# Embedding pairs and a three-layer tower: other chunks of pairs, layer 2 by tile, no filler matmuls

### What does this kernel compute?

```python
ids: (512, 39); tbl_f: (rows_f, 64); dense_ctx: (512, 16)
e = stack([tbl_f[ids[:, f]] for f in range(39)], axis=1)   # 512 x 39 x 64
s = sum(e, axis=-1)                                        # 512 x 39
z = s[:, ROW] * s[:, COL]                                  # 741 pairs, ROW < COL
h = concatenate([z, dense_ctx], axis=1)                    # 512 x 757
h = maximum(h @ W_top1 + b_top1, 0)                        # W_top1 757 x 512
h = maximum(h @ W_top2 + b_top2, 0)                        # W_top2 512 x 256
y = h @ W_top3                                             # 256 x 1
```

### Which lines change?

There are again six chunks of pairs, put together otherwise: the pairs with the last three big fields form a chunk of their own. The sums are copied out three times, after groups 3, 5 and 7. Each chunk with big fields, except one half of the mixed and of the late chunk, is picked by tiles of 128 examples in place of 256. The big sums are turned by tile, and in two parts for the last tile. `layer2` of a tile follows its own picks, always in the same bank, with b_top2 added by a matmul with a row of ones. The tables are loaded with one transfer for each half of a group, in another order among the loads. All `keep_clock` matmuls are gone. On VectorE `mask_picked(3)` now stands ahead of `sum_rows(4, 0)`, and `mask_picked(4)` and `(5)` directly follow the splits of their own groups.

```diff
-RANGES = [(0, 256), (256, 384), (384, 512)]
-FINISH = [(0, 256), (256, 512)]
-SNAP_AFTER = [3, 5, 6, 7]
-PICKS = [(0, 0, 256), (0, 256, 512), (1, 0, 256), (2, 256, 512), (3, 0, 256), (2, 0, 256), (4, 0, 256),
-         (3, 256, 384), (1, 256, 384), (3, 384, 512), (1, 384, 512), (5, 0, 256), (4, 256, 512), (5, 256, 512)]
-PIECES = [2, 2, 1, 2, 2, 2, 2, 2]
+SNAP_AFTER = [3, 5, 7]
+LATE = 3
+EARLY_SB, MID_SS, LAST_SS, MIXED, LATE_B = 1, 2, 3, 4, 5
+PICKS = [(0, 0, 256), (0, 256, 512), (EARLY_SB, 0, 128), (MID_SS, 0, 256), (MID_SS, 256, 512), (EARLY_SB, 128, 256),
+         (LAST_SS, 0, 256), (MIXED, 0, 256), (LATE_B, 0, 256), (LAST_SS, 256, 512),
+         (EARLY_SB, 256, 384), (MIXED, 256, 384), (LATE_B, 256, 384),
+         (EARLY_SB, 384, 512), (MIXED, 384, 512), (LATE_B, 384, 512)]
+FINISH = [(0, 256), (256, 384), (384, 512)]
+TURNS = [(0, 2), (1, 5), (2, None), (3, None), (3, None)]
...
+    with_b = bb + sb[0]
+    rest_ss = ss[1][P:] + ss[2]
+    rest_sb = with_b[P:] + sb[1] + sb[2]
+    chunks = [ss[0], with_b[:P], ss[1][:P], rest_ss[:P], rest_ss[P:] + rest_sb, late]
+    needs = [0, 0, 1, 2, 2, 2]
...
-                    for f in fields_of(g, h):
-                        for q in range(PIECES[g]):
-                            a, b = ((col0[f] * PIECES[g] + (q + e) * cols[f]) * D // PIECES[g] for e in (0, 1))
-                            sp.dma_start(table[:, a:b], tables[:, a:b]).then_inc(table_in[g][h], 16)
+                    fields = fields_of(g, h)
+                    a, b = col0[fields[0]] * D, col0[fields[-1] + 1] * D
+                    sp.dma_start(table[:, a:b], tables[:, a:b]).then_inc(table_in[g][h], 16)
...
+            load_table(3)
+            sp.dma_start(select[:, :, :, :], select_c).then_inc(select_in, 16)
+            load_w1(0)
+            load_dense(0)
+            load_table(4)
+            load_w1(EARLY_SB)
+            load_table(5)
+            load_w1(MID_SS)
+            load_table(6)
+            load_table(7)
+            load_w1(LAST_SS)
...
-                nc.vector.tensor_tensor(h2[:, t, :], L2_BANKS[t][:, 0:N2], tail[:, 0, :], ALU.add).then_inc(h2_made, 1)
-                dve.wait_ge(h2_made, t + 1)
-                nc.vector.scalar_tensor_tensor(h2_w3[:, t, :], h2[:, t, :], 0.0, tail[:, 1, :], ALU.max, ALU.mult,
+                nc.vector.scalar_tensor_tensor(h2_w3[:, t, :], PICK[:, 0:N2], 0.0, w3_all[:, :], ALU.max, ALU.mult,
                                                accum_out=y[:, t:t + 1]).then_inc(y_made, 1)
...
+            mask_picked(3)
             sum_rows(4, 0)
-            mask_picked(3)
+            multiply(0)
+            multiply(1)
             sum_rows(4, 1)
...
-            def keep_clock(stage, n):
...
+            def bias_layer2(t):
+                if t == 0:
+                    pe.wait_ge(b2_in, 16)
+                    pe.wait_ge(ones_made, 1)
+                    pe.wait_ge(masked_made, NG)
+                else:
+                    pe.wait_ge(y_made, t)
+                nc.tensor.matmul(PICK[:, 0:N2], ones_row[:, :], b2_row[:, :], start=True, stop=False)
...
+            turn_big(1)
+            pick(7)
             select_pairs(5)
+            add_up(7)
+            layer1(5)
             select_pairs(6)
             select_pairs(7)
+            layer1(6)
             select_pairs(8)
+            layer1(7)
+            select_pairs(9)
+            layer1(8)
             turn_big(2)
+            layer1(9)
             select_pairs(10)
             select_pairs(11)
+            bias_layer2(0)
+            layer2(0)
+            layer1(10)
             select_pairs(12)
+            bias_layer2(1)
+            layer2(1)
+            layer1(11)
+            layer1(12)
+            turn_big(3)
+            bias_layer2(2)
+            layer2(2)
             select_pairs(13)
+            select_pairs(14)
+            bias_layer2(3)
+            layer1(13)
+            layer1(14)
+            turn_big(4)
+            select_pairs(15)
+            layer1(15)
+            layer2(3)
```

More of the change, by code:

```diff
@@ L74, in plan @@
         known.append(next(s for s, last in enumerate(SNAP_AFTER) if g <= last))
[L75 to L91, removed]
+    early = nb - LATE
+    ss = [[(("s", i), ("s", j)) for j in range(ns) for i in range(j) if known[j] == s] for s in range(len(SNAP_AFTER))]
+    sb = [[(("s", i), ("b", j)) for i in range(ns) for j in range(early) if known[i] == s]
+          for s in range(len(SNAP_AFTER))]
+    bb = [(("b", i), ("b", j)) for j in range(early) for i in range(j)]
+    late = [(("s", i), ("b", j)) for i in range(ns) for j in range(early, nb)]
+    late += [(("b", i), ("b", j)) for j in range(early, nb) for i in range(j)]
+    with_b = bb + sb[0]
+    rest_ss = ss[1][P:] + ss[2]
+    rest_sb = with_b[P:] + sb[1] + sb[2]
+    chunks = [ss[0], with_b[:P], ss[1][:P], rest_ss[:P], rest_ss[P:] + rest_sb, late]
+    assert all(len(c) <= P for c in chunks)
+    needs = [0, 0, 1, 2, 2, 2]
     return small, big, cols, groups, chunks, needs
@@ L99, in dense_rows, with build @@
     return {0: (0, room), len(chunks) - 1: (room, DENSE)}
[L102 to L114, removed]
+def build(nc, rows, idx_big, ids_small, ids_col, shifts_c, pattern_c, tables, big_tables, dense, w1, w2, vectors, bias2,
+          weight3, ident_c, group_c, add_c, select_c, out):
     f32, bf16, i32 = mybir.dt.float32, mybir.dt.bfloat16, mybir.dt.int32
@@ L120, in build @@
     small, big, cols, groups, chunks, needs = plan(rows)
-    NS, NBIG, NG, NCH = len(small), len(big), len(groups), len(chunks)
+    NS, NBIG, NG, NCH, NSNAP = len(small), len(big), len(groups), len(chunks), len(SNAP_AFTER)
     KS, KB = PARTS * NS, PARTS * NBIG
+    KALL = B_AT + KB
+    EARLY = NBIG - LATE
+    assert KS <= B_AT and KALL <= P
     col0 = [sum(cols[:f]) for f in range(NS + 1)]
-    uses = selectors(chunks, NS, NBIG)
-    with_big = [any(b[0] == "b" for _, b in chunk) for chunk in chunks]
+    kinds = [[{pair[side][0] for pair in chunk} for side in (0, 1)] for chunk in chunks]
+    with_big = ["b" in ks[1] for ks in kinds]
     assert all(b - a <= HALF for _, a, b in PICKS)
@@ L186, in build @@
         SEL = (SEL_A, SEL_B)
[L187 to L195, removed]
+        idx_in, cols_in, shifts_in, pattern_in = sem("idx_in"), sem("cols_in"), sem("shifts_in"), sem("pattern_in")
         ids_in = [sem(f"ids_in{i}") for i in range(ID_TILES)]
[L199 to L202, removed]
+        ident_in, vec_in, group_in = sem("ident_in"), sem("vec_in"), sem("group_in")
+        add_in, select_in, w2_in, b2_in, w3_in = sem("add_in"), sem("select_in"), sem("w2_in"), sem("b2_in"), sem("w3_in")
         dense_in = {c: sem(f"dense_in{c}") for c in dense_of}
@@ L222, in build @@
         selected, factor_copied, z_made = sem("selected"), sem("factor_copied"), sem("z_made")
-        l1_done, h1_made, l2_done, h2_made, y_made = (
-            sem("l1_done"), sem("h1_made"), sem("l2_done"), sem("h2_made"), sem("y_made"))
-        tail_in = sem("tail_in")
+        l1_done, h1_made, l2_done, y_made = sem("l1_done"), sem("h1_made"), sem("l2_done"), sem("y_made")
         block = ctx.enter_context(nc.Block())
[L229 to L235, removed]
         def fields_of(g, h):
@@ L250, in factors, with turned, turns_before, bigs @@
             return SEL[k % 2][:, 0:b - a], SEL[k % 2][:, HALF:HALF + b - a]
+        def turned(r):
+            k = TURNS[r][1]
+            return (STACK if k is None else SEL[k % 2])[0:KB, 0:P]
+        def turns_before(k):
+            _, a, b = PICKS[k]
+            done = sum(1 for t, _ in TURNS if t * P < b)
+            return done - 1 if b == B and PICKS[k][0] != LATE_B else done
+        def bigs(r):
+            t = TURNS[r][0]
+            if t < TILES - 1:
+                return 0, NBIG
+            return (0, EARLY) if r == TILES - 1 else (EARLY, NBIG)
         @block.sync
@@ L327, in snap @@
             def snap(s):
+                if s == 0:
+                    act.wait_ge(stack_zeroed, 1)
                 act.wait_ge(stacked, SNAP_AFTER[s] + 1)
-                nc.scalar.copy(stack_s[:, s, :], STACK[0:KS, :]).then_inc(snapped, 1)
+                nc.scalar.copy(stack[0:KS, s, :], STACK[0:KS, :]).then_inc(snapped, 1)
             def copy_factor(k):
@@ L339, in copy_factor, with sum_big @@
                 nc.scalar.copy(factor[0:m, k % 2, 0:b - a], factors(k)[0][0:m]).then_inc(factor_copied, 1)
[L341 to L345, removed]
+            def sum_big(t):
+                act.wait_ge(gathered[t], 16 * NBIG)
+                for f in range(NBIG):
                     i = nc.scalar.activation(rows_b[:, t, f, :], rows_b[:, t, f, :], ACT.Copy,
                                              accum_out=sum_b[:, t, f:f + 1])
-                if h == 1:
-                    i.then_inc(big_summed, 1)
+                i.then_inc(big_summed, 1)
             def copy_turned(r):
-                a, b = RANGES[r]
+                t = TURNS[r][0]
```

(227 more changed lines are left out.)

230 lines of the change are left out of this document (89 added, 141 removed).

### What does the profiler show before the change?

The page is one execution under the profiler, slowest core; times in us unless marked ns, Lnnn a source line. Parts: engine busy times, 40 slices in busy tenths (PEclk is TensorE's granted clock), DMA queues, the critical chain, the costliest instruction groups (busy, mean ns, idle before and its releaser), DMA issues.

```text
span 81.4 us, 1030 instructions
## 1 busy us (share of the span) xinstructions
PE 66.5 (82%) x298; PEld 35.8 (44%) x298; DVE 45.0 (55%) x105; ACT 35.2 (43%) x93; POOL 38.2 (47%) x44
## 2 busy tenths in 40 slices
PE   0005778999999995299999999999999999999910
PEld 0001111211212231157833756855697878888800
DVE  2078579698991213959962989968311402034440
ACT  0324999998699550059103250033221381800000
POOL 1087867877778778677787787740000000000000
PEclk9999999999999999956999999999999999999999
DMA  1799999999999999999999410110000000000000
GB/s 30 212 292 326 334 341 321 339 382 381 315 276 215 219 330 343 336 338 339 294 319 388 135 44 16 32 30 2 0 0 8 0 0 0 0 0 0 0 0 1
DMA packets 11790, 14.12 MB, mean 173 GB/s; under 512 B 2467, under 2 KB 9123, under 8 KB 11786
## 3 DMA queue, kind: packets, MB, share of 16 engines
q1 hardware_dynamic: 9850, 12.44, 47.9%
q0 software_dynamic: 1280, 1.31, 6.9%
q10 hardware_dynamic: 656, 0.32, 1.7%
HBM read 14.06 MB, written 0.00 MB: 173 GB/s over the span
## 4 chain that ended last, share of the span: by engine, by line
PE 53%; SPq 21%; DMA 15%; issue 4%; DVE 2%; DVEq 0%
PE bank L714 28%; SPq L259 17%; DMA table<-in_small_tables 15%; PE bank L731 9%; PE bank L684 7%; PE bank L640 3%; PE bank L664 2%; PE bank L651 2%; PE bank L638 2%; PE bank L635 1%; DVE masked L478 1%; SPq L271 1%; SPq L270 1%; PE bank L694 1%; DVE h L516 1%
## 5 line engine op out<-in xcount | busy, mean ns | idle before, releaser
L302 POOL DMA_INDIRECT rows_b<-in_big_table,idx x40 | 38.0, 950 | 15.5 <-issue 11.9
L714 PE MATMUL bank<-z,w_s 128*128 128x256 f32 (+2 forms) x112 | 24.5, 362 | 0.0
L448 DVE TENSOR_REDUCE row_sum<-table 128x20 f32<-128x1280 f32 (+3 forms) x16 | 20.2, 1273 | 4.8 <-DMA table<-in_small_tables 4.6
L714 PEld LDWEIGHTS bank<-z,w_s 128*128 128x128 f32 (+1 forms) x112 | 18.8, 194 | 3.3 <-issue 0.5
L319 ACT ACTIVATE onehot<-bank 128x1024 bf16<-128x1024 f32 (+1 forms) x15 | 14.6, 1016 | 3.8 <-PE bank L614 3.8
L614 PE MATMUL bank<-bit_b,pattern 32*128 32x512 bf16 x29 | 8.0, 603 | 8.6 <-DMA pattern<-in_pattern 6.6
L485 DVE TENSOR_TENSOR z<-factor,bank 128x256 f32<-128x256 f32 (+3 forms) x14 | 5.4, 384 | 11.6 <-ACT factor L339 11.5
L635 PE MATMUL bank<-bit_b,ident 128*128 128x512 bf16 x26 | 9.5, 483 | 0.0
L339 ACT COPY factor<-bank 128x256 f32<-128x256 f32 (+3 forms) x14 | 4.8, 342 | 8.2 <-PE bank L684 8.0
L478 DVE TENSOR_TENSOR masked<-bank,col_mask 128x512 bf16<-128x512 f32 (+2 forms) x8 | 5.5, 687 | 4.8 <-PE bank L651 4.7
L614 PEld LDWEIGHTS bank<-bit_b,pattern 32*128 32x128 bf16 x29 | 1.4, 99 | 15.2 <-ACT onehot L319 7.7
(11 more groups left out here) (38 smaller groups left out, 41.4 us busy)
## 6 DMA issues: line engine op xcount, KB each, us to landing
table<-in_small_tables SPq DMA_DIRECT2D x30, 160.0 KB, 5.2
table<-in_small_tables SPq DMA_DIRECT2D x20, 128.0 KB, 3.5
w_s<-in_w SPq DMA_DIRECT2D x6, 256.0 KB, 7.7
table<-in_small_tables SPq DMA_DIRECT2D x4, 320.0 KB, 5.2
rows_b<-in_big_table,idx POOLq DMA_INDIRECT x40, 4.6
ids_s<-in_ids_small SPq DMA_DIRECT2D x2, 256.0 KB, 3.9
w_s<-in_w SPq DMA_DIRECT2D x1, 512.0 KB
select<-in_select SPq DMA_DIRECT2D x1, 348.0 KB
```

The costliest lines, as they stand in the source:

```text
L302: nc.gpsimd.indirect_dma_start(rows_b[:, t, f, :], None, big_tables[f], bass.IndirectOffsetOnAxis(ap=idx[:, k:k + 1], axis=0)).then_inc(ga ...
L448: nc.vector.tensor_reduce(row_sum[:, a:b], src, AX.X, ALU.add).then_inc(rows_summed, 1)
L714: w = nc.tensor.matmul(low[n][:, a:b], w1_s[0:rows_c, c, n * P:(n + 1) * P], z[0:rows_c, c, a:b], start=k == 0, stop=k in last_pick, skip_ ...
```

### How fast was the old version?

| | before |
|---|---|
| median of three runs | 83.05 us |
| profiled execution | 83.19 us |
| its span in the trace | 81.4 us |
| busy: TensorE matmul, VectorE, ScalarE, GpSimd | 66.5, 45.0, 35.2, 38.2 us |
| loads and gathers | 14.12 MB |
| granted TensorE clock, 35 to 40 us | 0.69 |
| granted TensorE clock, from 40 us | 1.00 |

### Did it help?

New time over old: 1.043, so slower.

The changed kernel takes 86.28 us (median of four runs, 86.21 to 86.8) where the kernel before takes 83.25 us: 1.043 times as long, with a 95% interval of 1.032 to 1.054. In some executions of most kernels here TensorE's granted clock fell to 0.5 for three to ten microseconds, and they are longer for it (two of the changed kernel, at a mean of 0.96, took 87.41 and 88.62 us and are not in its median), so the mean granted clock stands beside the time where that matters, 1.00 for an execution with no such fall on record.

A forecast was written before the change was run, and what follows sets the result against it. VectorE and table loads bound the kernel up to the last sums copy, TensorE behind it. Copy at about 51 us plus 28.4 us ends TensorE near 79.5 us; less 0.4, plus 0.5 for clock: about 2 us over before, 85.0 us, range 80.0 to 88.5.

The forecast's parts named there:

- The main cause: Around the last copy of the stacked sums: it comes some 5.5 us earlier, but more of layer 1 then stands behind it.
- Filler and clock: Rival theory of the experiments, no chance given: the loss is the missing filler and TensorE's slower clock.
- The forecast of the last copy at 51 us: VectorE's stacked sums: larger transfers and a denser order of work bring their last copy to about 51 us, some 5.5 us earlier.
- The filler: Filler on the chain, 4.6 us, lies ahead of 48 us where TensorE waits for VectorE anyway; 0.5 us added for clock risk.
- The forecast of 28.4 us of TensorE behind the copy: Behind the last copy: picks 13.8 us, layer 2 6.9, bias matmuls 1.7, selections and turns 4, last turn's wait 2.
- The end behind TensorE: After TensorE ends near 79.5 us: the bias add gone from the end gives back 0.4 us.
- The faster side: Strongest opposing case: whole-half loads end VectorE's waits, last copy at 45 us, kernel 79.5 us; faster by over 2% had chance 0.25.

### Why was the prediction right?

The forecast was 85.0 us, slower, in 80.0 to 88.5 us; 86.28 us were measured, 1.043 times the kernel before. Point by point:

- **The main cause.** The forecast was that the last copy of the stacked sums comes earlier, but that TensorE has more to do behind it than is gained. The change brings the last copy of the stacked sums 4.2 us forward (from 56.7 to 52.5 us) and lengthens what TensorE has to do behind it by 9.4 us (from 20.9 to 30.2 us). So the mechanism of the forecast holds. Two edits that only shorten this stretch (b_top2 added on VectorE in place of on TensorE, and the big fields of the last tiles summed and turned early) took it from 30.2 to 25.8 us, and the time from 86.3 to 84.0 us, although the last copy came 1.3 us later in the profile with both.
- **Filler and clock are not the cause.** The kernel before, with the new table transfers and without a single filler matmul, took 82.3 us with a stretch of 20.8 us behind its last copy, some 4 us less than the changed kernel. What is left between the two is the new chunks and copies, the order and shape of the other loads, picks and turns, and layer 2 by tile with its bias matmuls.
- **The forecast of the last copy at 51 us.** Measured 52.5 us. The table of group 4, for which VectorE had stood 2.96 us, was there in time. VectorE was held back by TensorE instead: VectorE waited 1.3 us for the pick of group 3 and 1.6 us for that of group 4, and the first eight layer 1 matmuls, between these two picks, took 3.75 us where the same eight took 1.97 us with filler put back.
- **The filler.** The forecast gave nothing back for the 4.6 us of filler that are gone, since by its account TensorE waits for VectorE there anyway, and added 0.5 us for a slower clock. Mis-sized. Leaving the filler out of the kernel before cost 1.6 us (1.021 times, interval 1.014 to 1.028), as a later last copy: 58.4 against 56.7 us. Part of that is the clock: its first record in the trace comes at 41.7 in place of 27.9 us, and the first sixteen layer 1 matmuls took 5.26 against 4.03 us. A table also came 1.5 us later in that execution, which is left unexplained, and how the 1.6 us divide is not shown.
- **The forecast of 28.4 us of TensorE behind the copy.** Measured 30.2 us. The work in it came out right as a sum, 26.4 us forecast and 26.2 us busy, but not term by term: the bias matmuls were put at 1.7 us, and busy time fell by 2.6 us when they were taken out; all the rest was put at 24.7 us and was 23.6 us. The waits were put at 2 us, for the last turn alone, and were 4.0 us. Three of them were overlooked. TensorE waited 0.8 us for the multiply of the first pick behind the copy, 0.7 us for the splits ahead of the turn of tile 2, and 1.1 us for VectorE to finish the third tile, since the bias of the fourth goes into the one bank that layer 2 uses.
- **The end behind TensorE, forecast as before less the 0.4 us of the bias add.** The add did go. The output transfer landed 1.8 us after the last VectorE work in the changed kernel's profile and 2.9 us after it in the one of before, which took another 1.1 us off. TensorE itself ended 5.1 us later than before (82.7 against 77.6 us) where 2.0 us were forecast. That the time came within 1.3 us of the forecast is in part luck: the shorter way of the output and the 0.5 us added for the clock covered part of the later copy and the under-sized waits.
- **The faster side, 79.5 us if whole-half loads let VectorE run without waits.** Its condition came half true: transfers ran at some 410 GB/s and VectorE waited for no table behind group 0's. The last copy did not come at 45 us; VectorE still waited 1.3 and 1.6 us for TensorE's picks, and what else held the copy back was not tested.

What stays open is how the 9.4 us divide exactly. Bias matmuls (2.8 us busy) and waits (4.0 us) were taken out in part by an edit. The 24 more layer 1 matmuls behind the copy (14.8 against 11.8 us busy), sixteen of them new because picks of 128 examples take as many matmuls as picks of 256, were read from the traces; no run moved them back.

### What carries over to other kernels?

When the end is one engine working without a gap behind a late event, count what stands behind that event, not the total: here the event came 4.2 us earlier and the kernel lost 3 us. Work cut into smaller parts can cost matmuls: two picks more made 128 layer 1 matmuls of 112. A layer done tile by tile in one bank can bring a wait for the reader of the tile before (1.1 us here, at the fourth tile), and an earlier start of it pays only where the engine would otherwise idle; TensorE hardly idled in this stretch before (0.1 us of 20.9). And a small bias on the engine that bounds the end need not be cheap: its one-row matmuls of 256 columns took 426 ns each, beside 390 ns for the 128-row ones of layer 2.

### What did the runs show of the hardware?

- The same program had no fall of the clock in one execution and stretches at half clock, 1.2 in place of 2.4 GHz, in others. The kernel before with whole-half transfers took 81.05 us in an execution with no fall on record and 86.35 us in one whose clock averaged 0.94, with 0.50 from 60 to 70 us; TensorE had been busy for 7.9 of the ten microseconds before that.
- A granted clock of 1.00 can also mean that there is no record yet. In the kernel before the first clock record stands at 27.9 us; four pick matmuls took 0.62 us at 27.15 us, ahead of it, and 0.40 us at 29.71 us, behind it. The trace of the changed kernel has no clock record at all, and its 1.00 from 30 to 35 us is no measured clock: four pick matmuls still took 0.62 us at 34.79 us, and eight of layer 1 took 3.75 us where they took 1.97 us with filler put back (first record at 27.1 us). So compare durations, too.
- With filler TensorE reached that speed earlier (first record at 27.9 us, with TensorE busy 7.95 of the 8 us up to 28 us, against 41.7 us in the kernel before without it, busy 4.1 of the same 8 us), and filler can still lose. It was worth 1.6 us in the kernel before, and cost about 2 us in the changed one (88.5 against 86.2 to 86.8 us, the 88.5 us from one execution), where it stood ahead of work that was ready.
- Whole-half transfers raised the best rates from 388 to about 420 GB/s, but a dip stayed in the kernel before: 251 to 295 GB/s from 20 to 28 us, with a wait of 4.50 us for the table of group 4. In the changed kernel it is gone (394 to 413 GB/s there). Two things differ there: the order of the loads, and the selector matrix, loaded shortly ahead of that table: 87 partitions before, 128 after. The Trainium skill, DMA: Bandwidth & Descriptors, section "Why a DMA increments its semaphore by 16 and not by 1", says that a transfer runs on the largest number of DMA engines, up to 16, that divides its outer dimension; by that, as an estimate, 87 rows get 3 engines and 128 rows get 16. The packets in the traces agree with it: the selector's 87 packets of 4 KB took 8.8 us, up to 27.4 us, mostly three at once and never more than four, in the kernel with whole-half transfers and without filler; its 128 packets of 3 KB in the changed kernel took 3.0 us, up to 16 at once. That the selector made the dip is not shown, since no run changed it alone.
